# The cell step's second half directly in front of the scores, and the constants on ScalarE's queue

## The diff under test

All four compute engines get a new order of their parts. On TensorE `step(i, 1)` moves from behind `experts(i, 1)` to a place behind `hidden(i, 0)` and in front of `scores(i)`; between the two stands only `out_inputs(i, 1)`, which does something only in the last seven rounds. `values(i)` and `step(i, 0)` now open the round, behind the `keys_values` that ends the round before. `LAG` and `USES` are written anew to suit the orders (left out below); the distances between the blocks (5, 8, 13) and the number of rounds stay. The constants (`wgt[1]`, signal `in_w1`: identity, masks, bias columns) are loaded on ScalarE's queue between blocks 0 and 2 of the weights and no longer on SyncE's, TensorE and GpSimd wait for them at their first use and not ahead of the loop, and the warm-up has four products and not five.

```diff
@@ -32,7 +32,7 @@
 
 NW, EARLY = 9, 5
 
-WARM = 5
+WARM = 4
 
 WK, WK1, WV, WV1 = range(4)
 WF, WI, UC, UO, UF, UI, WC, WX = range(8)
@@ -208,7 +208,6 @@
 
             load_x(0)
             load_c(0)
-            load_weights(e, 1)
             for c in (1, 2):
                 load_c(c)
                 load_x(c)
@@ -281,6 +280,8 @@
                 if lo == hi:
                     return
                 b = bank(i, "turnx")
+                if j == 0:
+                    e.wait_ge(sig("in_w1"), 16)
                 e.wait_ge(sig("n"), j + 1)
                 for k in range(lo, hi):
                     m = e.transpose(b[:, 128 * k:128 * k + 128], xn[:, j % 2, k, :], ident)
@@ -499,33 +500,32 @@
             e.wait_ge(sig("zeros"), 1)
             for n in range(WARM):
                 e.matmul(lstm[:, 0:256], acc[:, 0, :], acc[:, :, :], start=True, stop=True)
-            e.wait_ge(sig("in_w1"), 16)
             for i in range(FIRST, LAST):
                 if i == FIRST + 2:
                     project_bias()
+                values(i)
+                step(i, 0)
+                experts(i, 0)
+                turn_e(i, 3)
+                query(i)
+                expert_bias(i)
+                turn_x(i)
                 turn_e(i, 0)
+                project(i)
+                out_inputs(i, 0)
                 experts(i, 1)
-                step(i, 1)
-                turn_e(i, 3)
+                turn_e(i, 2)
+                turn_e(i, 1)
                 gate(i)
                 turn_w(i)
                 turn_r(i)
-                turn_e(i, 2)
                 hidden(i, 0)
-                out_inputs(i, 0)
+                step(i, 1)
+                out_inputs(i, 1)
                 scores(i)
                 hidden(i, 1)
                 cell_inputs(i)
-                turn_e(i, 1)
                 keys_values(i)
-                step(i, 0)
-                values(i)
-                query(i)
-                expert_bias(i)
-                out_inputs(i, 1)
-                experts(i, 0)
-                turn_x(i)
-                project(i)
             for n in (5, 6):
                 e.matmul(ENDS[n][:, 0:128], ident, bo1, start=True, stop=False, skip_group_check=True)
             e.wait_ge(sig("C"), 2 * NT + 1)
@@ -715,8 +715,8 @@
                 e.activation(CG[:, k % 3, 64:128], lstm[:, 256 + o:320 + o], ACT.Tanh,
                              bias=col[:, BC:BC + 1]).then_inc(sig("gates"), 1)
 
-            load_weights(e, 0)
-            load_weights(e, 2)
+            for n in (0, 1, 2):
+                load_weights(e, n)
             e.wait_ge(sig("in_w1"), 16)
             e.activation(identb[:, :], ident, ACT.Copy).then_inc(sig("identb"), 1)
             for i in range(FIRST, LAST):
@@ -730,27 +730,27 @@
                     e.activation(CG[:, 0, 0:64], col[:, CI:CI + 1].to_broadcast([P, 64]), ACT.Copy,
                                  scale=2.0).then_inc(sig("C"), 1)
                     e.wait_ge(sig("cell"), 1)
+                relus(i, 1)
+                scale(i)
+                keys_values(i)
+                gates(i, 0)
+                turn_e(i, 3)
+                exps(i, 0)
                 exps(i, 1)
-                exps(i, 0)
+                query(i)
+                turn_x(i)
+                turn_e(i, 0)
+                widen(i)
+                turn_e(i, 2)
+                turn_e(i, 1)
+                turn_w(i)
+                turn_r(i)
+                exps(i, 2)
+                gates(i, 1)
+                out_inputs(i, 0)
+                relus(i, 0)
+                exps(i, 3)
                 out_inputs(i, 1)
-                turn_x(i)
-                widen(i)
-                turn_e(i, 0)
-                gates(i, 1)
-                turn_w(i)
-                turn_e(i, 3)
-                turn_r(i)
-                turn_e(i, 2)
-                exps(i, 3)
-                relus(i, 0)
-                out_inputs(i, 0)
-                exps(i, 2)
-                relus(i, 1)
-                turn_e(i, 1)
-                scale(i)
-                gates(i, 0)
-                keys_values(i)
-                query(i)
             e.wait_ge(sig("uo"), 1)
             e.activation(cU[:, :], ENDS[5][:, 0:128], ACT.Copy).then_inc(sig("cU"), 1)
             begun = {"dve": 0, "pe": 0, "pool": 0}
@@ -971,36 +971,36 @@
                 if FIRST + 1 <= i < FIRST + 5:
                     bias_pieces(2 * (i - FIRST) - 2)
                     bias_pieces(2 * (i - FIRST) - 1)
+                differences(i, 1)
+                maxima(i, 2)
+                maxima(i, 3)
+                differences(i, 2)
+                differences(i, 3)
+                normal(i)
+                sums(i)
+                combine(i, 0)
+                stats_inputs(i)
                 combine(i, 1)
-                sums(i)
+                inverse(i)
                 combine(i, 2)
-                inverse(i)
+                project(i)
                 combine(i, 3)
                 combine(i, 4)
-                project(i)
                 combine(i, 5)
-                stats_attention(i)
+                update(i, 0)
                 combine(i, 6)
                 gate(i)
                 combine(i, 7)
+                combine(i, 8)
+                stats_attention(i)
+                stats_experts(i)
                 gate_top(i)
-                combine(i, 8)
-                stats_inputs(i)
+                spread(i)
                 update(i, 1)
-                stats_experts(i)
                 gate_index(i)
-                spread(i)
                 maxima(i, 0)
                 maxima(i, 1)
                 differences(i, 0)
-                maxima(i, 2)
-                differences(i, 1)
-                differences(i, 2)
-                maxima(i, 3)
-                normal(i)
-                combine(i, 0)
-                differences(i, 3)
-                update(i, 0)
             e.wait_ge(sig("xo0"), SPAN["W0"][1])
             e.wait_ge(sig("xo1"), SPAN["W1"][1])
             e.wait_ge(sig("uo"), 2)
@@ -1133,21 +1135,20 @@
             e.memset(ones[:, :], 1.0).then_inc(sig("ones"), 1)
             e.memset(Vb[:, 1, :, :, :, :, :], 0.0).then_inc(sig("cleared"), 1)
             e.wait_ge(sig("half"), 1)
-            e.wait_ge(sig("in_w1"), 16)
             for i in range(FIRST, LAST):
                 if FIRST + 6 <= i < FIRST + 10:
                     e.memset(Vb[:, 0, i - FIRST - 6, :, :, :, :], 0.0).then_inc(sig("cleared"), 1)
                 if i == FIRST + 10:
                     e.wait_ge(sig("cleared"), 5)
+                keys(i, 0)
                 gate_pieces(i)
                 spread_values(i)
-                add_bias(i)
                 keys(i, 1)
                 halves(i, 0)
                 spread(i)
+                halves(i, 1)
+                add_bias(i)
                 gate_sum(i)
-                halves(i, 1)
-                keys(i, 0)
             e.wait_ge(sig("xo0"), SPAN["W0"][1])
             e.wait_ge(sig("xo1"), SPAN["W1"][1])
             e.wait_ge(sig("cU"), 1)
```

More of the change, by code:

```diff
@@ L46 @@
 L1, L2, L3 = 5, 8, 13
-LAG = {"e0": 4, "y1": 3, "sB": 2, "e3": 4, "gate": 1, "turnw": 2, "rt": 4, "e2": 4, "h0": 2, "wx0": 3,
[8 rows of a table removed]
+LAG = {"pv": 5, "sA": 2, "y0": 3, "e3": 4, "q": 2, "yb": 3, "turnx": 1, "e0": 4, "p": 5, "wx0": 3, "y1": 3,
[8 rows of a table added]
 OFF = (0, L1, L2, L3)
@@ L61 @@
         "W0": (LAST_STEP - 6 - LAG["wx0"], (NW + 1) // 2), "W1": (LAST_STEP - 6 - LAG["wx1"], NW // 2)}
-USES = [("e0", "ET0", 4, "A", 1, 1), ("y1", "xm", 3, "F", 1, 1), ("e3", "ET3", 4, "A", 1, 1),
+USES = [("pv", "aT", 5, "A", 1, 1), ("y0", "acc", 3, "F", 8, 5), ("e3", "ET3", 4, "A", 1, 1),
[3 rows of a table added]
         ("gate", "sc", 1, "F", 1, 1), ("turnw", "weT", 2, "F", 1, 1), ("rt", "rT", 4, "A", 1, 1),
[6 rows of a table removed]
[3 rows of a table added]
 PLACE = {u[0]: k for k, u in enumerate(USES)}
```

## What the kernel has to compute

```python
x = x + xattn0(layernorm(x), ctx)    # 16 heads of 8; softmax over the 64 context rows
x = x + moe(layernorm(x))            # 8 experts 128x128x128, relu, top 2 by gate score
x = x + xattn1(layernorm(x), ctx)    # as the first, other weights, no biases
x = x + ffn1(x)

def step(c, xt):                     # ffn1: a recurrent cell, 128 steps of 64 rows
    ft = sigmoid(xt @ wf.T + c @ uf.T + bf)
    it = sigmoid(xt @ wi.T + c @ ui.T + bi)
    gt = tanh(xt @ wc.T + c @ uc.T + bc)
    return ft * c + it * gt
c_final = scan(step, c0, x)
ffn1(x) = tanh(x @ wo.T + c_final @ uo.T + bo)
```

## Baseline

| | |
|---|---|
| time, median of 3 runs | 853.44 us (852.15 to 854.73) |
| profiled execution, its time | 852.91 us |
| its span | 851.1 us |
| mean granted TensorE clock | 0.994 |
| busy: TensorE matmul / weight load | 825.9 us (97%) / 741.3 us (87%) |
| busy: VectorE | 768.9 us (90%) |
| busy: ScalarE | 793.9 us (93%) |
| busy: GpSimd | 682.4 us (80%) |

### One profiled run, no edit

How to read it: one execution, slowest core, us unless ns; L and a number is a source line. 1 busy time by engine, 2 the same in 40 slices (tenths; PEclk the granted TensorE clock), 3 DMA queues, 4 the chain that set the end, 5 groups by cost and what they waited for, 6 DMA issues and landing times. The chain is left out here.

```text
span 851.1 us, 41480 instructions
## 1 busy us (share of the span) xinstructions
PE 825.9 (97%) x15270; PEld 741.3 (87%) x15270; DVE 768.9 (90%) x2778; ACT 793.9 (93%) x2490; POOL 682.4 (80%) x1292
## 2 busy tenths in 40 slices
PE   6899999999999999999999999999999999999886
PEld 4688899999999999999999999999999999898674
DVE  6789999999999999999999999999999999989845
ACT  5899999999999999999999999999999999989764
POOL 5788988888888888888888888888888888878624
PEclk9999999999999999999999999999999999999999
DMA  9400000000000000000000000000000000000005
GB/s 330 183 3 3 2 3 4 3 3 4 3 3 3 3 4 3 4 3 3 3 3 3 3 3 3 4 3 3 4 3 3 4 3 4 3 3 3 3 3 198
DMA packets 6965, 17.67 MB, mean 21 GB/s; under 512 B 752, under 2 KB 2288, under 8 KB 6768
## 3 DMA queue, kind: packets, MB, share of 16 engines
q1 hardware_dynamic: 6480, 14.44, 4.5%
q10 hardware_dynamic: 288, 0.60, 0.2%
HBM read 10.84 MB, written 4.19 MB: 18 GB/s over the span
## 5 line engine op out<-in xcount | busy, mean ns | idle before, releaser
L824 DVE TENSOR_REDUCE mx<-ps 128x8 f32<-128x512 f32 (+1 forms) x288 | 173.1, 622 | 8.1 <-PE ps L321 7.7
L838 DVE TENSOR_TENSOR Ex<-ps,mx 128x512 f32<-128x512 f32 (+1 forms) x288 | 172.9, 621 | 0.2 <-issue 0.2
L1076 POOL TENSOR_TENSOR h<-Ex 128x512 f32<-128x512 f32 (+1 forms) x144 | 166.9, 1159 | 3.6 <-ACT Ex L632 3.3
L643 ACT ACTIVATE ET<-ps 128x512 f32<-128x512 f32 (+1 forms) x288 | 156.8, 546 | 6.9 <-PE ps L336 6.6
L632 ACT ACTIVATE Ex<-Ex 128x512 f32<-128x512 f32 (+1 forms) x288 | 162.7, 597 | 0.0
L336 PE MATMUL ps<-w,Ex 128*128 128x128 f32 x1024 | 162.3, 277 | 0.0
L681 ACT ACTIVATE hT<-ps,w 128x128 f32<-128x128 f32 x512 | 145.8, 374 | 11.2 <-PE ps L401 4.8
L930 DVE SCALAR_TENSOR_TENSOR acc<-ps,we,acc 128x128 f32<-128x128 f32 x448 | 148.4, 331 | 3.9 <-PE ps L422 1.3
L401 PEld LDWEIGHTS ps<-xT,w 128*128 128x128 f32 x1024 | 124.1, 191 | 24.6 <-issue 24.6
L401 PE MATMUL ps<-xT,w 128*128 128x128 f32 x1024 | 141.8, 281 | 0.0
L1060 POOL TENSOR_TENSOR rs<-ve,half 128x4 f32<-128x4 f32 (+3 forms) x77 | 71.6, 930 | 83.7 <-DVE ve L814 80.6
(11 more groups left out here) (108 smaller groups left out, 1785.7 us busy)
## 6 DMA issues: line engine op xcount, KB each, us to landing
cx<-ctx_dram SPq DMA_DIRECT2D x7, 512.0 KB, 12.9
x<-x_dram SPq DMA_DIRECT2D x7, 512.0 KB, 13.7
out_dram<-x SPq DMA_DIRECT2D x14, 256.0 KB, 2.7
w<-weights_dram SPq DMA_DIRECT2D x2, 512.0 KB, 6.4
w<-weights_dram SPq DMA_DIRECT2D x1, 576.0 KB, 8.7
out_dram<-x SPq DMA_DIRECT2D x4, 128.0 KB, 2.6
w<-weights_dram ACTq DMA_DIRECT2D x1, 328.0 KB, 4.1
w<-weights_dram ACTq DMA_DIRECT2D x1, 256.0 KB, 3.5
```

Source lines behind the costliest of these rows:

```text
L643: e.activation(ET[:, j % 2, r, lo:hi, :, :], b[:, 256 * lo:256 * hi].rearrange("p (c w q) -> p c w q", c=hi - lo, w=2), ACT.Copy).then_inc ...
L824: e.tensor_reduce(mx[:, j % 2, r, 4 * lo:4 * hi], b[:, 256 * lo:256 * hi].rearrange("p (j k) -> p j k", k=64), AX.X, ALU.max).then_inc(sig ...
L838: e.tensor_tensor(Ex[:, j % 2, r, 256 * lo:256 * hi].rearrange("p (j k) -> p j k", k=64), b[:, 256 * lo:256 * hi].rearrange("p (j k) -> p ...
L1076: e.tensor_tensor(u, v[:, :, :, 0:32], v[:, :, :, 32:64], ALU.add).then_inc(sig("half1"), 1)
```

## On the chip

Run time stayed within half a per cent, down by 0.35%.

| | before | after |
|---|---|---|
| time, median | 853.87 us (852.15 to 855.11, 8 runs) | 850.54 us (849.26 to 854.63, 8 runs) |
| ratio, 95% interval | | 0.9965 [0.9954, 0.9976] |
| profiled execution, time and span | 852.91, 851.1 us | 854.63, 852.8 us |
| a round in the middle | 12.21 us | 11.98 us |

By the ratio the kernel is 0.35% faster. A second measurement of the same kernel, among the experiments, gave 848.6 us against 853.59, a ratio of 0.9939 [0.9922, 0.9956]. The profiled execution after is the slowest of its eight, so the time is not read from its span; a second trace (span 846.2 us) is used where it matters.

A forecast was written before the change was run, and what follows sets the result against it. The prediction took TensorE, busy for all of 200 us mid-run, as the limit, with ScalarE capping the gain. From 853.4 us it took 7.0 for the cell step and 0.5 for the start: about 846 us, between 839 and 856.

The forecast's parts named there:

- the start: At GpSimd's first use of the statistics, moving the constants' wait and load to another queue would save 0.5 us.
- The term for the cell step: On TensorE, a good half of the second half's 0.19 us loss returns: 0.11 us in 64 rounds, 7.0 us.
- ScalarE's cap: ScalarE's idle time, 3.1 of 200 us, caps the gain at 0.19 us a round, 12 us in 64 rounds.
- The way to the other side: ScalarE's new order waits 0.3 us a round for inputs, costing 0.11 us more each: 860 us; slower given 0.15.

## Looking back

### Why the prediction had the direction right and the size wrong

The prediction was 846 us, between 839 and 856, from 7.0 us for the cell step's second half, and 0.5 us for the start; it gave 0.72 to faster. The kernel took 850.54 us against 853.87 in a first measurement (ratio 0.9965), and 848.6 against 853.59 in a second (0.9939). The forecast gain of 7.4 us was over twice the 3.3 us of the first and one and a half times the 5.0 of the second. The direction, and the idea that the kernel gains what TensorE loses at the second half's borders, held. That 850.54 us lies within the range is in part luck, as two errors worked against each other: a steady round gained twice what was forecast, and over half of what 64 such rounds would give was lost elsewhere.

**The main cause.** The kernel is faster because TensorE changes the shape of its pieces once less in each round. The steady round falls from 12.21 to 11.98 us. With one of the hidden part's four full-size products put between the second half and the scores, and the same work otherwise, there is one such change more; the round is 12.17 us and the kernel takes 857.96 us. With the order of the cell step's first half and the values put back alone it is 12.01 us: that part of the reorder has 0.03 of the 0.23 us. The Trainium skill, in "TensorEngine Tiling (Array Packing)", section Key Properties, says that a change of the tiling mode, and not just of the tile, drains TensorE. The traces agree as far as the count goes: by that rule a round had six such changes before (12.21 us), has five now (11.98, and 12.01 with the first half and the values swapped) and six again with the product in between (12.17).

The shares are these. One change was worth 0.19 us by that experiment. Read from the parts around the second half it was 0.16 us: 0.09 from the experts' products in front of it, 0.06 from the transposes behind it, 0.01 from the half itself. The other 0.08 us, rounding apart, lie around the first half. Of these 0.03 go with the order of the first half and the values, and no run put back the rest: the experts, and no longer the query, now stand behind the two. Nor did a run put the second half back alone in the full rounds.

**Where the prediction failed: what the orders cost elsewhere stood at nothing.** It multiplied its gain by all 64 rounds with a cell step, and had only one loss in view, of ScalarE, that did not come. 0.23 us in 64 rounds would be 14.7 us. In the 48 rounds from the 16th to the 64th scores it is 11.0, and the others lie almost all in the run-down, where nothing came back. In the second of two traces of the changed kernel the span is only 4.9 us less than before: of the 11.0 us, 2.7 went into gaps and 3.3 into a longer run-down. The losses are of three kinds.

- The run-down. From the 64th scores to the end the kernel took 118.6 us before and takes 121.9 in the second trace (125.3 in the first, with a lower clock over part of it). The second half now stands so that only the scores lie between it and the next cell inputs, and in the last rounds scores are short and the hidden parts are gone; TensorE then waits 1.49 us for VectorE's update in one of them, and 0.95 for the update of the first half, which stands behind five expert sums. With the first half's update moved ahead in the last 13 rounds, and then the second half put back in the last eight as well, a stretch of six rounds in it went from 59.5 us to 58.5 and 57.5, against 56.7 before. The other part of the loss, a wait of 2.0 to 2.2 us for ScalarE's copy of the prepared outputs, was left by both; before, TensorE stood still there for 0.70 us, and for no engine that the profile names. Neither edit made a difference that the time shows.
- Gaps on TensorE in the middle of the run, of 0.2 to 0.9 us, all in the values or the cell step's first half beside them, and put down to no other engine. They cost about 2 to 4.5 us between the 16th and the 64th scores in the six traces of kernels whose round is 11.98 or 12.01 us, and 0.1 to 0.2 us in those of 12.17 and 12.21. They fall into the same stretches of the run, 280 to 300, 450 to 495 and 625 to 665 us, though not each trace has them in all three. Their cause is open; no run took it apart.
- The clock. The mean granted clock was 0.993 over 34 runs of the kernel before and 0.990 over the twelve runs of the changed one. Among runs of one and the same kernel, 0.001 of clock goes with 0.4 to 0.5 us. So some 1.3 to 1.6 us, an estimate from these runs, were given back here. The low stretches lie mostly at the start:

```profile
8.00:28.00 20.00, 14.36 (x174) 9.69 (x174) 14.72 (x53) 13.33 (x47) 12.08 (x21) 0.83 1.03 403
```

```profile
8.00:28.00 20.00, 16.96 (x167) 11.19 (x167) 12.90 (x46) 11.90 (x42) 11.15 (x19) 0.57 1.03 409
```

The first line is the stretch from 8 to 28 us before, the second that in the first trace of the changed kernel (the clock is the number after the busy times). In this one the clock stood at 0.50, the lower of its two levels (1.2 GHz), from 10 to 24 us, and the 16th scores came 2.5 us later than before. In the second trace of the changed kernel it was back at full by 20 us, and the 16th scores were on time. TensorE had waited before it fell, for instance 1.06 us for ScalarE up to 8.03 us in that second trace; but before the change it had waited 0.93 us up to 8.42 us, and the clock was still 1.00 at 10 to 12 us. With the old loads and five warm-up products the clock of the stretch was 0.74, as in the second trace, so the warm-up isn't shown to be the cause; why the clock fell earlier after the change is open.

**The term for the cell step was too small.** The prediction took 0.13 us, by which the half standing alone between full-size products is longer than the other half, and 0.06 us on the transposes behind it, and guessed that a good half of the 0.19 us, 0.11 us a round, comes back. The round gained 0.23. Of the 0.13 us only 0.01 came back: the half takes 0.47 us with the 32x64 pieces of the scores behind it, as it took 0.48 with full-size products there. The 0.06 us came back whole. The term had left out the products in front of the half, which are held up as well: they took 0.99 us before and 0.90 now. And it had left out the parts around the first half. The query, which stood behind the values, fell from 0.55 to 0.45 us, and the first experts, now behind the first half, rose from 0.94 to 1.00. This error alone would have made the kernel faster than forecast, not slower.

**The start.** The prediction counted 0.5 us for the moved load. GpSimd did begin 1.16 us earlier (4.49 and not 5.65 us). But it then waited 1.59 us for VectorE's next statistics, and began its second use of them at 6.92 us, where it was 6.80 before. With the load, the waits and the warm-up put back alone, the kernel took 848.80 us, 0.9938 of the kernel before, and the changed one of the same measurement 0.9939. A term of 0.5 us is too small to be told by these times, and the trace shows its lead lost by 7 us.

**ScalarE's cap.** The prediction took ScalarE's idle time, 3.1 of 200 us, for the most that a round could gain, 0.19 us. The round gained 0.23, and ScalarE's busy time fell with it, from 196.90 / 200 x 12.21 = 12.02 us a round to 196.79 / 200 x 11.98 = 11.79. The same instructions show less busy time, so that busy time was not a floor. The way to the other side that the prediction named, a wait of 0.3 us a round on ScalarE, did not come: TensorE is busy for the whole stretch from 200 to 400 us in the first trace of the changed kernel.

### What to carry to other kernels

Where a full TensorE sets the pace, count the changes of shape in one round, those between two kinds of small pieces too, and price one by the whole neighbourhood: the end of the part in front, the part itself and the start of the part behind. Here one change was worth 0.19 us of a 12 us round. Multiply such a gain only by the rounds in which that engine sets the pace (48 of the 64 here), and look at the run-down by itself: an order that hides a recurrent chain behind other work in the full rounds can expose it when that work runs out.

### What the runs showed of the hardware

- One full-size float32 product placed between 128x32 pieces and 32x64 pieces took 0.41 us in place of 0.25.
- A half of the cell step (24 records of 128x32) took 0.35 us with other 128x32 pieces on both sides. With full-size products on both sides it took 0.48, and with full-size products in front and 32x64 pieces behind 0.47: a change between two kinds of small pieces cost as much as one to full size.
- TensorE had gaps of 0.2 to 0.9 us with no engine to wait for, in the six traces with rounds of 11.98 to 12.01 us and there only in the run of 128x32 pieces that makes up the values and the cell step's first half; not in the two with 12.17 and 12.21 us.
- The granted clock of the first 30 us differed between two traces of the same kernel, 0.57 and 0.74 over 8 to 28 us, and the 16th scores came 2.5 us apart.
